# Order of the blocks in the feed-forward way down: seven blocks of two row groups ahead of the eighth

### What is the reference?

```python
def _L0_ffn_ref(x, w1_w, w1_s, w2_w, w2_s, h1_w, h1_s, h2_w, h2_s, w3_w, w3_s):
    D_IN, D_HID = (256, 1024)
    def _tlin(x, w, s):
        return jnp.einsum('bsi,oi->bso', x, w) * s
    h = jax.nn.silu(_tlin(x, w1_w, w1_s)) * _tlin(x, w2_w, w2_s)
    h = jax.nn.gelu(_tlin(h, h1_w, h1_s), approximate=False)
    h = jax.nn.gelu(_tlin(h, h2_w, h2_s), approximate=False)
    return _tlin(h, w3_w, w3_s)
x = L0_attn_x                                    # (1, 4096, 256)
x = _layernorm(x + _L0_attn_ref(x, ...), axis=-1)
x = _layernorm(x + _L0_ffn_ref(x, ...), axis=-1)
```

### Which lines change?

The way down of each pass takes the blocks in another order. Blocks 0 to 6 of group 0 come first as before, each behind its wait; then blocks 0 to 6 of group 2; then the wait for block 7, block 7 of group 0, all of group 1, block 7 of group 2 and all of group 3. While both accumulations are open, they lie in different PSUM banks. The matmuls and the waits are the same in number.

```diff
-                for s in range(SUB):
-                    for k in range(KF):
-                        if s == 0:
-                            pe.wait_ge(lo_ready, SPLITS * i + 2 * KF + k + 1 + RING)
-                        for c, part in parts(hid_hi[:, 0, k, s * P:(s + 1) * P], hid_lo[:, 0, k, s * P:(s + 1) * P]):
-                            mm = nc.tensor.matmul(row_psum[:, s // 2, s % 2], part, weights(w5[:, k]),
-                                                  start=(k, c) == (0, 0), stop=(k, c) == (KF - 1, 1))
-                    if s % 2:
-                        mm.then_inc(down_ready, 1)
+                def down(s, k):
+
+                    for c, part in parts(hid_hi[:, 0, k, s * P:(s + 1) * P], hid_lo[:, 0, k, s * P:(s + 1) * P]):
+                        mm = nc.tensor.matmul(row_psum[:, s // 2, s % 2], part, weights(w5[:, k]),
+                                              start=(k, c) == (0, 0), stop=(k, c) == (KF - 1, 1))
+                    return mm
+
+                for k in range(KF - 1):
+                    pe.wait_ge(lo_ready, SPLITS * i + 2 * KF + k + 1 + RING)
+                    down(0, k)
+                for k in range(KF - 1):
+                    down(2, k)
+                pe.wait_ge(lo_ready, SPLITS * i + 3 * KF + RING)
+                down(0, KF - 1)
+                for k in range(KF):
+                    mm = down(1, k)
+                mm.then_inc(down_ready, 1)
+                down(2, KF - 1)
+                for k in range(KF):
+                    mm = down(3, k)
+                mm.then_inc(down_ready, 1)
```

### What does the profiler show before the change?

The page is one execution under the profiler, slowest core; times in us unless marked ns, Lnnn a source line. Parts: engine busy times, 40 slices in busy tenths (PEclk is TensorE's granted clock), DMA queues, the critical chain, the costliest instruction groups (busy, mean ns, idle before and its releaser), DMA issues. The chain is left out here.

```text
span 2330.1 us, 36647 instructions
## 1 busy us (share of the span) xinstructions
PE 2251.0 (97%) x13794; PEld 1255.2 (54%) x13794; DVE 1702.8 (73%) x2841; ACT 1450.8 (62%) x2833; POOL 227.8 (10%) x381
## 2 busy tenths in 40 slices
PE   5999999999999999999999999997999999999998
PEld 2544444444444444444444444423888888888886
DVE  2878999997899998999998899963453653653632
ACT  2247788777788786788877788885343343443342
POOL 2541000101100001000011100010000000000000
PEclk8988999998999998999998999998999999999999
DMA  7753000008100012010014100033000100100000
GB/s 230 214 189 95 13 13 13 19 29 253 39 20 20 12 39 64 20 33 18 10 45 144 42 6 6 6 96 113 28 9 27 36 9 27 36 9 27 9 10 10
DMA packets 73330, 118.55 MB, mean 51 GB/s; under 512 B 11520, under 2 KB 36864, under 8 KB 72976
## 3 DMA queue, kind: packets, MB, share of 16 engines
q1 hardware_dynamic: 63696, 103.20, 14.2%
q10 hardware_dynamic: 7440, 12.85, 1.7%
q0 software_dynamic: 2048, 0.56, 0.1%
HBM read 80.37 MB, written 48.30 MB: 55 GB/s over the span
## 5 line engine op out<-in xcount | busy, mean ns | idle before, releaser
L592 DVE TENSOR_REDUCE chunk_max<-psum 128x1 f32<-128x512 f32 (+3 forms) x2176 | 1313.8, 668 | 184.4 <-PE psum L412 96.3
L564 ACT ACTIVATE probs<-psum 128x512 f32<-128x512 f32 (+3 forms) x2304 | 1115.1, 597 | 304.4 <-PE psum L434 299.1
L434 PE MATMUL psum<-Qs,Ks 54*128 54x512 f32 (+3 forms) x2304 | 829.4, 452 | 3.6 <-ACT w_early L530 1.4
L409 PE MATMUL psum<-Ks,Qs 52*128 52x512 f32 (+3 forms) x2304 | 755.7, 426 | 21.8 <-DMA Ks<-parts_dram 20.2
L434 PEld LDWEIGHTS psum<-Qs,Ks 54*128 54x128 f32 x2304 | 382.3, 191 | 588.7 <-ACT probs L564 544.8
L454 PE MATMUL y_psum<-probs,Vs 128*32 128x512 f32 (+3 forms) x4608 | 591.1, 586 | 12.1 <-POOL probs L648 10.3
L409 PEld LDWEIGHTS psum<-Ks,Qs 52*128 52x128 f32 x2304 | 377.9, 190 | 89.0 <-DVE chunk_max L592 48.7
L908 PE MATMUL hid_psum<-hid_hi,Ks 128*128 128x512 f32 x1024 | 406.5, 397 | 0.0
L908 PE MATMUL hid_psum<-hid_lo,Ks 128*128 128x512 f32 x1024 | 404.5, 395 | 0.0
L1056 DVE TENSOR_TENSOR hid_lo<-full_f,hid_hi 128x512 fp32r<-128x512 f32 x192 | 134.9, 703 | 270.7 <-ACT hid_hi L976 269.7
L974 ACT ACTIVATE full_f<-hid_psum,scales 128x512 f32<-128x512 f32 x128 | 88.2, 689 | 311.5 <-PE hid_psum L908 287.1
(11 more groups left out here) (83 smaller groups left out, 1108.3 us busy)
## 6 DMA issues: line engine op xcount, KB each, us to landing
parts_dram<-w_early SPq DMA_DIRECT2D x32, 512.0 KB, 3.3
Ks<-parts_dram SPq DMA_DIRECT2D x192, 64.0 KB, 2.7
Qs<-parts_dram SPq DMA_DIRECT2D x144, 64.0 KB
yT_dram<-acc ACTq DMA_DIRECT2D x32, 256.0 KB, 2.7
Ks<-ffn_w_copy_dram SPq DMA_DIRECT2D x16, 512.0 KB, 12.0
Vs<-v_ones_dram SPq DMA_DIRECT2D x24, 256.0 KB, 2.9
yT<-yT_dram SPq DMA_DIRECT2D x32, 128.0 KB
sums<-yT_dram SPq DMA_DIRECT2D x32, 128.0 KB
```

The costliest lines, as they stand in the source:

```text
L409: mm = nc.tensor.matmul(psum[:, r % RINGS, at:at + w], Qs[rows, tb, slot, u * P:(u + 1) * P], Ks[rows, g % 2, c, slot, 0:w], start=True, s ...
L434: nc.tensor.matmul(psum[:, bank[e], 0:TB - skip], Ks[rows, g % 2, s // SUB, slot, (s % SUB) * P:(s % SUB + 1) * P], Qs[rows, tb, slot, ski ...
L564: nc.scalar.activation(probs[:, e % PSLOTS, 0:TB - skip], psum[:, bank[e], 0:TB - skip], ACT.Exp).then_inc(exp_done, 1)
L592: nc.vector.reduce_max(chunk_max[:, tb, half, slots[0]:slots[-1] + 1, u, c], psum[:, r % RINGS].rearrange("p (s k) -> p s k", s=len(slots) ...
```

### How long did it take before?

| | |
|---|---|
| time, median of 3 runs | 2318.41 us (2318.17 to 2320.48) |
| profiled execution: its time, its span | 2331.79 us, 2330.1 us |
| TensorE matmul busy | 2251.0 us, 97% of the span |
| VectorE busy, ScalarE busy | 1702.8 us (73%), 1450.8 us (62%) |
| way down (L924) in the feed-forward part | 512 matmuls, 62.1 + 61.2 us busy |
| granted TensorE clock, mean | 0.969 of full speed |

### What was expected?

TensorE was taken to set the time in the feed-forward stage; removing its stop in eight passes should save about 5.9 us: 2318.4 - 5.9 = 2312.5 us, likely between 2311.0 and 2315.2 us.

### Did it help?

The kernel needs nearly the same time, 0.32% less.

| | before | after |
|---|---|---|
| time, median of 22 runs each | 2327.9 us (2317.11 to 2335.5) | 2317.85 us (2308.11 to 2329.44) |
| ratio, 95% interval | | 0.9968 (0.9953 to 0.9983) |
| profiled execution: span, mean granted clock | 2330.1 us, 0.969 | 2322.5 us, 0.970 |

The kernel became 0.32% faster by the ratio, 7.4 us of 2327.9 us, with an interval of 4.0 to 10.9 us; the medians lie 10.05 us apart. Both kernels spread over some 20 us from run to run, so the times alone do not size the gain; the traces do.

What follows compares the result with a forecast made beforehand.

Steps and rivals of the forecast that it cites:

- the mechanism of the prediction: Feed-forward down projection: 14 independent matmuls, 1.7 us, put ahead of the wait for the eighth hidden block cover TensorE's stop.
- The size of the stop: Down projection: each pass loses 0.70 to 0.78 us by matmul starts, 5.6 to 6.2 us in eight passes.
- Nothing new took its place: Feed-forward passes: no added matmul, weight load or wait; gate wait of 1.9 us unchanged, tail still on the last matmul.
- The way to a slower kernel: Down projection: three breaks per pass drain the array at 0.39 us each, 9.4 us in all, giving 2321.9 us; chance 0.03.
- the first term of the sum: Whole kernel: 2318.4 us as the time before the change, from which 5.9 us were subtracted.
- The chances: Whole kernel: faster 0.77, within 0.2% (4.6 us) 0.20, slower 0.03.

### Why the forecast gain was right and the forecast time was not

**The main cause: a stop of TensorE that is now filled.** In each of the eight feed-forward passes TensorE used to stop in the way down, because group 0 (the first 128 rows) needs the eighth hidden block while two GELUs on ScalarE and a subtraction on VectorE still work on it. With seven blocks of group 2 in front of that wait the stop is gone: TensorE's 4.0 us of waits on that block fell to none, and from the first way down to the last matmul the profile shows 612.61 us instead of 618.75 us. With the new order kept and only the wait put back in front of the filling work, the same stretch took 618.70 us and the time came back to that of before (ratio 1.0006, interval 0.9976 to 1.0036). So the mechanism of the prediction held.

**The size of the stop was right.** It was put at 0.70 to 0.78 us per pass from the distances between starts, 5.9 us in all, although the idle figure said 0.5 us. Measured: 0.78 us in seven passes, 0.70 us in the last, 6.2 us. Runs compared at equal mean clock differ by 5.9 us (2324.4 and 2318.5 us at 0.974, about ±0.7 us at 95%). The extra 0.10 us behind a stop goes with the weight loads. First the two loads for block 7 before the change, then the first of them after it:

```profile
1702.89 0.19 PEld L924 LDWEIGHTS row_psum<-w_early,hid_hi 128*128 128x128 f32 x1 [0.71 <-DVE hid_lo L1056]
1702.99 0.19 PEld L924 LDWEIGHTS row_psum<-w_early,hid_lo 128*128 128x128 f32 x1
```

```profile
1702.36 0.19 PEld L922 LDWEIGHTS row_psum<-w_early,hid_hi 128*128 128x128 f32 x1
```

In the stopped pass the load starts with its own matmul, at 1702.89, and the next matmul follows after 0.22 us; in the running stream it starts at 1702.36, one matmul ahead of its own at 1702.48, and the step is 0.12 us. That the late load causes the 0.10 us fits these starts, but no run tested it alone. The Trainium skill, "TensorE: Matmul & The Clock Gate", section "Step-by-step: what each phase is for", says that weight loads are pulled ahead of matmuls in flight; the trace agrees, with 0.12 us between starts although a load lasts 0.19 us.

**Nothing new took its place**, as forecast. TensorE's only other wait in the passes, 1.9 us for VectorE's gating of the first hidden layer, stayed as it was, and VectorE still starts on the last bank 0.3 us after the last matmul's start. With only two blocks in front of the wait the stretch took 614.91 us: 4 x 0.117 us of the stop were covered per pass and 0.29 us remained, so 14 matmuls were more than needed.

**The way to a slower kernel did not come.** It had a chance of 0.03 and supposed that TensorE drains when an accumulation is broken off. The starts at those breaks are 0.12 us apart, and the kernel with the breaks but without the cover took 618.70 us for the stretch, the original 618.75 us.

**What failed is the first term of the sum, "2318.4 - 5.9".** The 2318.4 us were taken as the level of before, and the range of 2311.0 to 2315.2 us held only doubts about the stop. But three runs within 2.3 us of each other happened to lie at the fast end: 22 runs of the same kernel go from 2317.1 to 2335.5 us with a median of 2327.9 us, and after came out at 2317.85 us, 2.6 us above the range. With 2327.9 us as its first term the sum gives 2322.0 us; the 4.2 us from there to 2317.85 us cannot be told from the spread, as the interval of the measured gain, 4.0 to 10.9 us, holds 5.9 us. The spread goes with TensorE's granted clock, and in the two executions profiled below it arises in attention. Runs of before at a mean clock of 0.978 took 2316.6 to 2318.8 us, at 0.968 2334.0 to 2335.2 us. The rows show where: three stretches of 100 us in attention and the stretch of the way downs, first of the kernel before, then of the changed one with the wait put back (columns: start:end us, length, busy us of PE, PEld, DVE, ACT, POOL with counts, PEclk, DMA share, GB/s):

```profile
500.00:600.00 100.00, 97.08 (x656) 43.17 (x652) 81.73 (x138) 70.90 (x155) 13.13 (x24) 0.86 0.54 167
900.00:1000.00 100.00, 98.45 (x670) 42.56 (x668) 85.63 (x142) 76.21 (x165) 10.44 (x18) 0.93 0.16 46
1200.00:1300.00 100.00, 98.19 (x683) 43.22 (x682) 86.29 (x146) 74.19 (x158) 10.62 (x20) 0.91 0.32 111
1710.00:2311.00 601.00, 595.99 (x2764) 487.89 (x2764) 282.88 (x473) 233.02 (x360) 22.84 (x20) 1.00 0.06 19
```

```profile
500.00:600.00 100.00, 96.96 (x711) 43.47 (x707) 89.15 (x151) 76.60 (x168) 13.08 (x24) 1.00 0.54 164
900.00:1000.00 100.00, 98.49 (x716) 42.71 (x712) 89.38 (x151) 78.64 (x167) 9.54 (x18) 1.00 0.12 34
1200.00:1300.00 100.00, 96.92 (x699) 42.46 (x698) 89.02 (x151) 75.03 (x164) 13.57 (x25) 0.98 0.31 108
1690.00:2300.00 610.00, 604.62 (x2830) 496.08 (x2829) 283.58 (x474) 234.06 (x362) 22.82 (x20) 1.00 0.06 19
```

In attention the granted clock is 0.86, 0.93 and 0.91 in one execution and 1.00, 1.00 and 0.98 in the other, and from 500 to 600 us TensorE starts 656 matmuls in the one and 711 in the other; in the way downs and all between them the clock is 1.00 in both. The two agree to 0.05 us from the first way down to the last matmul, though their spans differ by 13.6 us (2330.1 and 2316.5 us), all of it ahead of the first way down. The page of before already held the warning: its profiled execution took 2331.79 us at a clock of 0.969, 13.4 us above the median of the three runs.

**The chances** gave 0.77 to a gain of over 0.2%, from 5.9 us, which is 0.25%. The ratio gives 0.32% with 0.17 to 0.47%; the traces and the comparison at equal clock give 0.25 to 0.27%. The direction and the size stand; that it lies above 0.2% is likely rather than proved by the times.

**What stays open** is what makes the clock fall in attention in one execution and not in another. No run here shows it. The changed code runs behind attention, and the kernel before and the changed one both have runs at either end, with mean clocks from 0.967 to 0.978 and from 0.966 to 0.981.

### What carries over to other kernels?

When the first consumer of a stage stops on the last block of the stage before it, put independent work on the blocks that are already there in front of that wait, and open it in another PSUM bank. (The Trainium skill, "PSUM — Partial Sum Buffer", section "The four PSUM rules", says that two accumulations open at once in the same bank and partitions cannot both start with the clearing flag; no run here shows it, as the second one here was opened in the other bank.) Size a stop by the distances between starts, not by the recorded idle time, which was 0.5 us for a loss of 0.78 us and zero for a loss of 0.29 us. And before a time is forecast from a few runs, compare the profiled execution's time and clock with them: here the difference between the two was more than twice the gain.

### What did the runs show that was not expected?

With the kernel's wait for the eighth block put ahead of the whole way down, TensorE was idle for about 2.16 us in each pass. That was followed by a fall of its granted clock in two of eight passes and by none in the other six; a fall cost 1.5 us, more than half of what the stop cost. Stops of 0.5 us were followed by none in the sixteen passes of the two profiled executions that had them.

The time follows the mean granted clock closely: 22 runs of the changed kernel, from 2308.11 us at 0.980 to 2329.44 us at 0.967, lie within 2.2 us of one straight line of time against clock. The stretch from the first way down to the last matmul is the same to 0.05 us at mean clocks of 0.969 (before) and 0.978 (new order, wait put back).
